# Fill matmuls in the first stage, bounds and pads read one expert at a time, and weight halves moved out of the drain

## The edit

Three things change. (1) TensorE gets matmuls whose results are overwritten: 3 before the transposes of `prob` in each step, 8 before the transposes of `xn2`, and 21 when the table of bounds is ready, ahead of reading the bounds. (2) SP and ACT read one expert's bound just ahead of that expert's loop, and not all eight at once; ACT issues the pads of the next expert at each expert's start, and not all seven before the first; SP waits for the pads of one expert at a time. (3) Eight steps are unrolled at the front and not six, and each of the eight steps left in the loop splits one expert's weights; the drain splits none.

```diff
+FILL_STEP, FILL_NORM, FILL_TABLE = 3, 8, 21
...
-            for t in range(6):
+            for t in range(E):
                 at(t)
-            with eng.Fori(3, GROUPS // 2) as m:
+            with eng.Fori(E // 2, GROUPS // 2) as m:
...
+        def block_bound(eng, e):
+            return eng.value_load(until_i[0:1, e:e + 1], min_val=1, max_val=TOKENS * 2 // GROUP + E)
...
# sync
-            bounds = block_bounds(sp)
-            sp.wait_ge(pad0_out, 16)
...
+            bounds = [0, block_bound(sp, 0)]
             with sp.Fori(0, bounds[1]) as i:
...
+                sp.wait_ge(pad0_out, 16)
                 load_block(own * GROUP, i)
-            sp.wait_ge(pads_out, 16 * (E - 1))
...
             for e in range(1, E):
+                bounds.append(block_bound(sp, e))
+                sp.wait_ge(pads_out, 16 * e)
...
# scalar (vector: the same with low_halves)
-                if not isinstance(t, int) and q == 0:
-                    high_halves(m - 3)
-                if isinstance(t, int) and GROUPS <= t < GROUPS + 3:
-                    high_halves(t - GROUPS + 5)
+                if not isinstance(t, int):
+                    high_halves(2 * m + (q - E))
...
-            bounds = block_bounds(act)
+            act.wait_ge(table_ok, 1)
+            act.wait_ge(pads_ok, 1)
...
             round_x(0)
-            act.wait_ge(pads_ok, 1)
-            for e in range(1, E):
-                n = act.value_load(count_i[0:1, e:e + 1], min_val=0, max_val=TOKENS)
-                act.dma_start(slots[bass.ds(n + e * CAP, GROUP), :]..., pad_rows[:, :, :]).then_inc(pads_out, 16)
+            bounds = [0]
             for e in range(E):
+                bounds.append(block_bound(act, e))
+                if e + 1 < E:
+                    n = act.value_load(count_i[0:1, e + 1:e + 2], min_val=0, max_val=TOKENS)
+                    act.dma_start(slots[bass.ds(n + (e + 1) * CAP, GROUP), :]..., pad_rows[:, :, :]).then_inc(pads_out, 16)
...
# tensor
+            def fill(tile, n):
+                for _ in range(n):
+                    nc.tensor.matmul(tiles(tile), ident_b[:, :], mask_b[:, :, :], start=True, stop=True)
...
                     if later(g1):
                         pe.wait_ge(prob_t_ok, g1)
+                    fill(ps_tp, FILL_STEP)
                     for j in range(SUB):
                         pe.wait_ge(exp_ok, SUB * g1 + (j + 1))
...
                     if later(gx):
                         pe.wait_ge(xn2_t_ok, gx)
+                    fill(ps_t3, FILL_NORM)
                     for j in range(SUB):
                         pe.wait_ge(xn2_ok, SUB * gx + (j + 1))
...
             by_steps(pe, step)
+            pe.wait_ge(table_ok, 1)
+            pe.wait_ge(z_ok, GROUPS)
+            fill(ps_z, FILL_TABLE)
             bounds = block_bounds(pe)
```

More of the change, by code:

```diff
@@ L331, in by_steps @@
                 at(t)
+        def block_bound(eng, e):
+            return eng.value_load(until_i[0:1, e:e + 1], min_val=1, max_val=TOKENS * 2 // GROUP + E)
         def block_bounds(eng):
             eng.wait_ge(table_ok, 1)
-            return [0] + [eng.value_load(until_i[0:1, e:e + 1], min_val=1, max_val=TOKENS * 2 // GROUP + E)
-                          for e in range(E)]
+            return [0] + [block_bound(eng, e) for e in range(E)]
         def pairs_and_rest(eng):
@@ L621, in _ @@
             round_x(0)
-            act.wait_ge(pads_ok, 1)
-            for e in range(1, E):
-                n = act.value_load(count_i[0:1, e:e + 1], min_val=0, max_val=TOKENS)
-                act.dma_start(slots[bass.ds(n + e * CAP, GROUP), :].rearrange("(p s) r -> p s r", s=SUB),
-                              pad_rows[:, :, :]).then_inc(pads_out, 16)
-            for e in range(E):
+            bounds = [0]
+            for e in range(E):
+                bounds.append(block_bound(act, e))
+                if e + 1 < E:
+                    n = act.value_load(count_i[0:1, e + 1:e + 2], min_val=0, max_val=TOKENS)
+                    act.dma_start(slots[bass.ds(n + (e + 1) * CAP, GROUP), :].rearrange("(p s) r -> p s r", s=SUB),
+                                  pad_rows[:, :, :]).then_inc(pads_out, 16)
                 with act.Fori(bounds[e], bounds[e + 1]) as i:
@@ L848, in step @@
                     first_stats(t + 1)
[L849 to L852, removed]
+                if not isinstance(t, int):
+                    low_halves(2 * m + (q - E))
             def low_halves(e):
```

## The program it belongs to

```python
# layer 1, x: (128, 64, 128)
n  = layernorm(x)
Wh = n @ W
e  = leaky_relu(Wh @ a[:D] + (Wh @ a[D:]).T, 0.2)
e  = where(adj > 0, e, -inf)
x  = x + elu(softmax(e) @ Wh)
# layer 2, E = 8 experts, K = 2 of them for each token
n  = layernorm(x)
top, idx = top_k(n @ Wg.T + bg, 2)
p  = softmax(top)
for e in range(8):
    h   = relu(n @ W1[e].T + b1[e])     # 512 wide
    out = out + combine[..., e] * (h @ W2[e].T + b2[e])
x  = x + out
```

## Baseline

| what | before |
| --- | --- |
| median of the runs | 511.45 us |
| the profiled execution, its span | 511.94 us, 509.8 us |
| busy PE, DVE, ACT, POOL | 393.7, 376.2, 317.7, 328.1 us |
| granted TensorE clock, 60 to 100 us | 0.91 |
| granted clock, 100 to 130, 130 to 160, 160 to 190 us | 0.79, 0.73, 0.80 |
| granted clock, 206 to 240 us | 0.50 |
| granted clock, 260 to 470 us | 1.00 |
| PE busy in 260:470 | 210.00 of 210 us |
| start of one read of a bound on SP to that of the next, chain of waits, 224.47 to 228.77 us | 0.54 to 0.82 us |
| `mask_b` matmul (512 columns, bf16), start to start of the next, at 136.14 us | 0.38 us |

### One profiled run, no edit

One profiled execution on the slowest core, in us unless ns is written; L12 is line 12 of the kernel. 1 busy time (PEld: TensorE's weight loads), 2 busy tenths in 40 slices (PEclk: granted clock), 3 DMA queues, 4 the chain that ended last, 5 costly groups with the idle time before them and its releaser, 6 DMA issues.

```text
span 509.8 us, 9135 instructions
## 1 busy us (share of the span) xinstructions
PE 393.7 (77%) x2044; PEld 313.4 (61%) x2044; DVE 376.2 (74%) x1373; ACT 317.7 (62%) x724; POOL 328.1 (64%) x305
## 2 busy tenths in 40 slices
PE   2866787887888974305899999999999999999100
PEld 1654566565666753204588888888888888888000
DVE  5799887988787786440677777777777777777924
ACT  1566777768676776300777777777777777777000
POOL 1243688777877788774077666676766767566554
PEclk9889897959596786555999999999999999999655
DMA  5584122332222222235222222222222222225988
GB/s 140 157 328 149 39 88 86 108 109 88 83 88 88 88 88 89 88 106 183 85 78 83 83 83 84 83 83 80 86 78 83 85 82 81 71 83 194 378 263 259
DMA packets 55060, 59.66 MB, mean 117 GB/s; under 512 B 7552, under 2 KB 40704, under 8 KB 54784
## 3 DMA queue, kind: packets, MB, share of 16 engines
q1 hardware_dynamic: 36880, 35.41, 23.2%
q0 software_dynamic: 8704, 17.97, 9.7%
q10 hardware_dynamic: 9456, 6.06, 3.7%
HBM read 26.75 MB, written 24.28 MB: 100 GB/s over the span
## 4 chain that ended last, share of the span: by engine, by line
PE 37%; POOL 25%; issue 13%; DVE 9%; DMA 7%; ACT 2%; SPq 2%; ACTq 1%; POOLq 0%; DVEq 0%
POOL expert_slots L484 17%; POOL moe_rows L497 7%; PE bank L1123 5%; PE bank L1120 5%; PE bank L1121 5%; PE bank L1106 5%; PE bank L1107 5%; PE bank L1110 5%; PE bank L1087 2%; PE bank L1095 2%; POOL rstd L474 2%; DVE bn L680 2%; DMA moe_rows<-hexp,ysi 2%; DMA moe_rows<-xr,ysi 1%; DMA rows<-xn 1%
## 5 line engine op out<-in xcount | busy, mean ns | idle before, releaser
L484 POOL DMA_INDIRECT expert_slots<-rows,slot_i x128 | 130.0, 1016 | 39.1 <-issue 36.6
L497 POOL DMA_INDIRECT moe_rows<-hrelu,ysi x40 | 43.7, 1092 | 42.4 <-DVE ysi L923 24.7
L1120 PE MATMUL bank<-hh,w_hi 128*128 128x512 f32 x144 | 59.8, 415 | 2.6 <-DVE hh L933 2.6
L641 ACT ACTIVATE yb<-bank,b_sb 128x512 f32<-128x512 f32 x36 | 24.8, 690 | 55.2 <-PE bank L1123 55.2
L933 DVE CAST hh<-z 128x512 fp32r<-128x512 f32 x36 | 17.8, 494 | 56.1 <-ACT z L632 56.1
L1106 PE MATMUL bank<-xh,w_hi 128*128 128x512 f32 x144 | 57.3, 398 | 0.8 <-ACT xh L619 0.8
L1123 PE MATMUL bank<-hl,w_hi 128*128 128x512 f32 x144 | 57.1, 396 | 0.0
L1110 PE MATMUL bank<-xl,w_hi 128*128 128x512 f32 x144 | 57.0, 396 | 0.0
L1107 PE MATMUL bank<-xh,w_lo 128*128 128x512 f32 x144 | 57.0, 395 | 0.0
L1121 PE MATMUL bank<-hh,w_lo 128*128 128x512 f32 x144 | 56.9, 395 | 0.0
L497 POOL DMA_INDIRECT moe_rows<-hexp,ysi x40 | 42.9, 1073 | 17.7 <-issue 9.8
(11 more groups left out here) (143 smaller groups left out, 1107.7 us busy)
## 6 DMA issues: line engine op xcount, KB each, us to landing
xs<-expert_slots SPq DMA_DIRECT2D x36, 260.0 KB, 2.7
rows<-xn SPq DMA_DIRECT2D x32, 256.0 KB
x_all<-x SPq DMA_DIRECT2D x16, 256.0 KB, 3.1
w_raw<-w_t SPq DMA_DIRECT2D x2, 2048.0 KB, 11.7
w_raw<-moe_rows SPq DMA_DIRECT2D x16, 256.0 KB, 6.5
out<-x_all ACTq DMA_DIRECT2D x16, 256.0 KB, 4.1
w_hi<-moe_rows SPq DMA_DIRECT2D x9, 256.0 KB, 4.5
expert_slots<-rows,slot_i POOLq DMA_INDIRECT x128
```

The lines of the kernel that those rows point to most:

```text
L484: nc.gpsimd.indirect_dma_start(out=slots, out_offset=bass.IndirectOffsetOnAxis(ap=slot_i[q][:, k * SUB + j:k * SUB + j + 1], axis=0), in_= ...
L497: nc.gpsimd.indirect_dma_start(out=moe_rows, out_offset=bass.IndirectOffsetOnAxis(ap=ysi[b][:, t:t + 1], axis=0), in_=ys[b][:, t, :], in_o ...
L641: nc.scalar.activation(yb[:, :], ps_y[:, :], ACT.Identity, bias=b2_sb[:, e:e + 1]).then_inc(yb_ok, 1)
L1120: nc.tensor.matmul(ps_y[:, :], w2_hi[:, e, c, :], hh[:, c, :], start=c == 0, stop=False)
```

## Timing with the edit

Slower: a run takes 7.3% more time than it did.

The kernel became slower: 549.67 us (median of 9 runs, 548.0 to 552.89) against 512.03 us (10 runs, 510.67 to 513.57), a ratio of 1.0733 with a 95% interval of 1.0709 to 1.0757. The profiled execution has a span of 547.0 us, 37.2 us more than before.

A forecast was written before the change was run, and what follows sets the result against it. It took POOL to bound the first stage and saw the gain in the passage to the second: 10.8 - 2 - 1 gives 7.8 us less, 503.7 us, 8 times in 10 between 499.5 and 508.5; faster 0.87.

The forecast's parts named there:

- I put the stage at 1 us longer: First stage: two more splits on DVE run beside scatters that end before the table; the stage gets 1 us longer.
- POOL sets the pace of the first stage: First stage: bound by POOL's 128 scatters of 1.016 us and their issue, 0.3 us each; faster TensorE can't shorten that.
- The fills: First stage: fills lift the clock from about 0.75, mostly inside existing PE waits; loop gains about what it loses.
- The way to a slower kernel: Fills stay at low clock, delay each step's transposes by 1.5 us, POOL waits in some 12 steps: 519 us; slower 0.09.
- The drain: Before the table at 222.4 us: two splits of 1.28 us on DVE leave, about 2.4 us less.
- SP's reads of the bounds: From the table to the load at 231.12 us: seven of eight reads leave, about 0.6 us each, 4.3 us less.
- ACT's pads and a warm clock: Passage to PE's second product: only one of seven pads stays, 2.6 us; warm clock saves about 1.5 us on first product.
- PE's reads of eight bounds behind the 21 fills: Passage: if PE reads bounds only after the fills, it is ready some 4 us late; half counted, 2 us.
- The shift should reach the end: Second stage: PE has no idle time from 260 to 470 us, so the 7.8 us gained should reach the end.

## Review

### Why the prediction was wrong

It forecast 503.7 us, 7.8 us less, within 499.5 to 508.5; measured were 549.67 us.

The main cause is a wait that the prediction did not see. Each expert's weights are split by two engines: ScalarE (ACT) makes the high halves, and VectorE (DVE) makes the low halves from them. The change puts ACT's high halves and DVE's low halves of one expert into the same step, each at that step's end. Before, DVE's came one step later, when the high halves had been done for 4.5 us. Now DVE waits in eight steps for ACT's last work, 55.2 us in all, and what stands behind it in DVE's program waits with it, though its inputs are there by then; ACT, TensorE (PE) and GpSimd (POOL) then wait in turn. Ten steps, eight of them with this wait, took 116.09 us before and take 162.08 us, 45.99 us more. With ACT's high halves moved to the head of its step, and nothing else, the changed kernel took 504.35 us instead of 549.67 us; with the halves of the kernel before moved alone, without fills and with the old bounds and pads, it took 557.28 us.

- **The step that failed** is "I put the stage at 1 us longer, as two more splits on DVE run beside scatters that end before the table". It counted the splits as work alone, and as work they cost no more than that: with the same splits and no wait a step takes 11.6 us, as before. The wait of DVE for ACT within a split it put at nothing, where it was 55.2 us. What was not looked at is which step each half of a split stands in. On ACT it was `q == 0`; on DVE it was `q == 1`, which the shortened diff ahead leaves out with "the same"; after the change both have the same condition. The trace of the kernel before would have shown the price: DVE gets to its low halves at 135.74 us, and ACT reaches the end of the same step at 143.23 us, 7.5 us later. In the changed kernel a wait is 6.9 us on average.
- **POOL sets the pace of the first stage** was right for the kernel before and for the one with the high halves moved (11.6 us a step in both), and wrong for the changed one: POOL waited 53.8 us for DVE.
- **The fills** (matmuls whose results are overwritten) should lift the clock of the first stage from about 0.75: not shown. In stretches of 30 us from 100 to 190 us the granted clock was 0.89 to 0.94 with the fills and the high halves moved to the head, and 0.89 to 0.94 without a fill, with bounds and pads alone changed; a step took 11.6 us in both.
- **The way to a slower kernel** that the prediction named, fills that delay the transposes, was not it. Without any fill the changed kernel took 553.27 us in one run, and DVE's wait for the high halves was 58.7 us.
- **The drain** (the last four steps, which now split no weights), forecast at 2.4 us less: from POOL's last `rstd`, which it makes once a step, to DVE's last operation on the table of bounds (`due_i`) it was 19.08 us and is 15.98 us, 3.1 us less, and 16.05 us in the kernel with the high halves moved.
- **SP's reads of the bounds**, forecast at 4.3 us less: from `due_i` to the load of the first block it was 8.91 us and is 4.47 us, 4.4 us less.
- **ACT's pads and a warm clock**, 2.6 and 1.5 us: from the load to PE's second product it was 13.38 us and is 8.47 us, 4.9 us less. With bounds and pads alone changed, and no fills, it was 10.60 us, so 2.8 us came without the fills; the other 2.1 us, between two executions, came with them.
- **PE's reads of eight bounds behind the 21 fills**, feared at 4 us and counted at 2 us: nothing that shows. In the kernel with the high halves moved the fills end at 226.17 us, and the transposes start 0.30 us later, released by the load of the block. PE did not wait for the fills to read: the reads stand from 220.60 to 226.25 us in that trace, beside the fills (from 219.33 us).
- **"The shift should reach the end"** failed by 4.7 us. Every change of expert at which ACT sends a pad lengthens a block from 6.41 us to about 7.2 us, six times. The prediction took "no idle time of PE" for a stage whose length is fixed, and did not ask what ACT's moved work costs in its new place. With bounds and pads alone changed, 507.75 us, the same six blocks are long.
- **Luck**: with the high halves moved to the head the time, 504.35 us, comes close to the forecast, but not by its sum. In that trace the drain gave 3.0 us and the passage from the table to PE's second product 9.4 us, against 8.8 us forecast for both (10.8 less the 2 for PE's reads), and ten steps took 115.76 us and not longer than before; the stage behind took 4.2 us of it back.

The long blocks are a matter of reading, too. The windows of 300 to 400 us, of the kernel before and then of the changed one (busy us and instructions of PE, PEld, DVE, ACT and POOL, granted clock, DMA share, GB/s):

```profile
300.00:400.00 100.00, 100.00 (x503) 83.33 (x502) 77.13 (x156) 76.67 (x127) 68.89 (x63) 1.00 0.26 81
```

```profile
300.00:400.00 100.00, 99.86 (x484) 79.33 (x483) 73.83 (x150) 73.02 (x121) 62.73 (x61) 1.00 0.28 91
```

PE's busy time hardly differs, while the matmuls done fall from 503 to 484. The weight loads' busy time shows it, 83.33 and 79.33 us. The Trainium skill, in "Perfetto Trace Analysis", section "Identifying the Most-Contended Engine", has it that matmul busy time is no good measure of how close a kernel is to TensorE's peak, since matmuls are pipelined, and that the busy share of the weight loads is a better one. These two rows agree that it is the better measure.

### What to carry to other kernels

When a diff moves work of two engines that pass data to each other, look first at the distance between producer and consumer, in steps, before and after; busy time says nothing of it. Work that is the last of one engine's step must not be waited for at the end of another engine's same step: put it at the head of the step, or keep the consumer one step behind. A trace of before shows the price: how much later the producer's step ends than the consumer gets there. Work that leaves a passage lands somewhere: look for the wait at its new place, and where PE is called 100% busy count blocks or matmuls in a stretch of time.

### What the runs showed of the hardware

The granted clock was not what set the first stage's time here. The kernel before and the one with bounds and pads alone run the same first stage. Their profiled executions show granted clocks of 0.79, 0.73 and 0.80, and of 0.94, 0.89 and 0.89, in the stretches of 100 to 130, 130 to 160 and 160 to 190 us, and their steps are 11.6 us both times.

With bounds and pads alone, TensorE is busy for 2.26 us of the 22 us from 206 to 228 us, and from 228.4 to 235.5 us its granted clock is 0.50 (1.2 GHz): the first matmuls of 512 columns in the second stage start 0.43 us apart (231.32 and 231.75 us). In the changed kernel the 21 fills keep it busy from 264.29 us on, the granted clock from 271.7 to 277 us is 1.00 (2.4 GHz), and these matmuls start 0.23 us apart (274.37 and 274.60 us). Between the changed kernel without fills and with them the first product, up to the start of the second, went from 5.25 to 3.91 us, 1.3 us less. PE's eight reads of bounds stand behind the fills in its program and ran beside them, from 265.6 to 271.3 us in the changed kernel where the fills ran from 264.29 to 271.89 us; they added no time that shows. The Trainium skill, in "TensorE: Matmul & The Clock Gate", section "Wait — 56ns, not 53.3ns?", gives 426.7 ns from start to start for 512 columns at the low clock and 215.7 ns at the high one; the first agrees with these rows, the second is a little below them.
